# Two buffer pairs for the turned tokens of the experts, and two sequences per loop body

### What is the reference?

```python
def _L0_ffn_ref(hidden_states, w_gate, w1_e, w3_e, w2_e, w1_s, w3_s, w2_s):
    x = hidden_states.reshape(-1, H)
    weights, idx = _gate(x, w_gate)                 # sigmoid(x @ w_gate.T), grouped top 4 of 16
    combine = (jax.nn.one_hot(idx, E, dtype=x.dtype) * weights[..., None]).sum(1)
    g = jax.nn.silu(jnp.einsum('th,efh->tef', x, w1_e))
    u = jnp.einsum('th,efh->tef', x, w3_e)
    routed = jnp.einsum('tef,ehf,te->th', g * u, w2_e, combine)
    shared = _swiglu(x, w1_s, w3_s, w2_s)
    return (routed + shared).reshape(shape)

h = encoder(...)
h = h + attention(_layernorm(h))
h = h + _L0_ffn_ref(_layernorm(h), ...)
```

### Which lines change?

`yT_next`, the function `move` and its two semaphores are gone. Two pairs of buffers, `yT[0]` and `yT[1]`, take the turned tokens of even and odd sequences; the logits and the up projections read the pair that the turn wrote, and the first up projection waits for the second turn's low half (`yT_lo`). As the pair has to be known when the code is made, the loop has three trips of two steps each.

```diff
-        yT = pair("yT", [P, KD, T])
-        yT_next = pair("yT_next", [P, KD, T])
+        yT = [pair(f"yT{i}_", [P, KD, T]) for i in range(2)]
...
-            with eng.Fori(0, BATCH - 2) as v:
-                slots(v + 1, v, True, True, True)
-                end(v + 1, v, True, True, True)
-            slots(BATCH - 1, BATCH - 2, True, True, False)
...
+            with eng.Fori(0, BATCH // 2 - 1) as p:
+                for i in range(2):
+                    slots(2 * p + i + 1, 2 * p + i, 1 - i, True, True, True)
+                    end(2 * p + i + 1, 2 * p + i, 1 - i, True, True, True)
+            slots(BATCH - 1, BATCH - 2, 1, True, True, False)
...
-            def move(w):
-                wait(act_e, u_ps, 18 * w)
-                act_e.activation(yT[0][:, :, :], yT_next[0][:, :, :].bitcast(F32), ACT.Copy).then_inc(moved_hi, 1)
...
-            def move(w):
-                wait(dve, u_ps, 18 * w)
-                dve.tensor_copy(yT[1][:, :, :], yT_next[1][:, :, :].bitcast(F32)).then_inc(moved_lo, 1)
...
-                        pe.wait_ge(moved_hi, v + 1)
-                        pe.wait_ge(moved_lo, v + 1)
+                        pe.wait_ge(yT_lo, 2 * v + 2)
...
-                    m = passes(pe, bank[:, :], (hi[:, c:c + P], lo[:, c:c + P]), (yT[0][:, k, :], yT[1][:, k, :]),
+                    m = passes(pe, bank[:, :], (hi[:, c:c + P], lo[:, c:c + P]), (yT[par][0][:, k, :], yT[par][1][:, k, :]),
```

More of the change, by code:

```diff
@@ L930, in experts @@
         yT_ps, yT_hi, yT_lo = sem("yT_ps"), sem("yT_hi"), sem("yT_lo")
-        moved_hi, moved_lo = sem("moved_hi"), sem("moved_lo")
         gate_ps, gate_exp, gate_step = sem("gate_ps"), sem("gate_exp"), sem("gate_step")
@@ L958, in schedule @@
             begin()
-            slots(0, -1, True, False, True)
-            end(0, -1, True, False, True)
-            with eng.Fori(0, BATCH - 2) as v:
-                slots(v + 1, v, True, True, True)
-                end(v + 1, v, True, True, True)
-            slots(BATCH - 1, BATCH - 2, True, True, False)
-            end(BATCH - 1, BATCH - 2, True, True, False)
-            slots(BATCH, BATCH - 1, False, True, False)
-            end(BATCH, BATCH - 1, False, True, False)
+            slots(0, -1, 0, True, False, True)
+            end(0, -1, 0, True, False, True)
+            with eng.Fori(0, BATCH // 2 - 1) as p:
[3 more added lines that the diff above has]
+            slots(BATCH - 1, BATCH - 2, 1, True, True, False)
+            end(BATCH - 1, BATCH - 2, 1, True, True, False)
+            slots(BATCH, BATCH - 1, 0, False, True, False)
+            end(BATCH, BATCH - 1, 0, False, True, False)
         block = ctx.enter_context(nc.Block())
@@ L1094, in act_low, with slots @@
                 pool.tensor_tensor(lo[:, :], act_f[:, :], hi[:, :].bitcast(F32), ALU.subtract).then_inc(act_lo, 1)
-            def slots(w, v, attn, moe, more):
+            def slots(w, v, par, attn, moe, more):
                 for k in range(SLOTS):
@@ L1122, in begin @@
                 pool.wait_ge(hmask2_ready, 1)
-            schedule(pool, begin, slots, lambda w, v, attn, moe, more: None)
+            schedule(pool, begin, slots, lambda w, v, par, attn, moe, more: None)
         @block.scalar
@@ L1181, in oT_high, with yT_high @@
                 act_e.activation(oT[0][:, c, :], ps_o, ACT.Copy).then_inc(oT_hi, 1)
-            def yT_high(w, j):
+            def yT_high(w, par, j):
                 act_e.wait_ge(yT_ps, 2 * w + j + 1)
-                act_e.activation(yT_next[0][:, :, 2 * j * P:(2 * j + 2) * P], ps_yT, ACT.Copy).then_inc(yT_hi, 1)
-            def move(w):
-                wait(act_e, u_ps, 18 * w)
-                act_e.activation(yT[0][:, :, :], yT_next[0][:, :, :].bitcast(F32), ACT.Copy).then_inc(moved_hi, 1)
+                act_e.activation(yT[par][0][:, :, 2 * j * P:(2 * j + 2) * P], ps_yT, ACT.Copy).then_inc(yT_hi, 1)
             def gate_exp_of(w):
@@ L1207, in slots @@
                     if attn and k in (12, 15):
-                        yT_high(w, (k - 12) // 3)
+                        yT_high(w, par, (k - 12) // 3)
                     if attn and k == 16:
@@ L1222, in slots @@
                             xT_high(w + 1, 1)
-            def end(w, v, attn, moe, more):
-                if attn:
-                    move(w)
             def begin():
@@ L1231, in begin @@
                 xT_high(0, 1)
-            schedule(act_e, begin, slots, end)
+            schedule(act_e, begin, slots, lambda w, v, par, attn, moe, more: None)
         @block.vector
@@ L1330, in y_norm, with yT_low @@
                                   ALU.mult).then_inc(y_ready, 1)
-            def yT_low(w, j):
+            def yT_low(w, par, j):
                 dve.wait_ge(yT_hi, 2 * w + j + 1)
-                hi, lo = (yT_next[n][:, :, 2 * j * P:(2 * j + 2) * P] for n in range(2))
+                hi, lo = (yT[par][n][:, :, 2 * j * P:(2 * j + 2) * P] for n in range(2))
                 dve.tensor_tensor(lo, ps_yT, hi.bitcast(F32), ALU.subtract).then_inc(yT_lo, 1)
-            def move(w):
-                wait(dve, u_ps, 18 * w)
-                dve.tensor_copy(yT[1][:, :, :], yT_next[1][:, :, :].bitcast(F32)).then_inc(moved_lo, 1)
             def silu(v, e):
@@ L1448, in slots @@
                     if attn and k in (12, 15):
-                        yT_low(w, (k - 12) // 3)
+                        yT_low(w, par, (k - 12) // 3)
                     if moe:
@@ L1485, in slots, with end @@
                         gate(v, k + 3)
-            def end(w, v, attn, moe, more):
+            def end(w, v, par, attn, moe, more):
                 if moe:
                     add_expert(v, SLOTS - 2, 1, attn)
-                if attn:
-                    move(w)
-                if moe:
                     add_expert(v, SLOTS - 1, 0, attn)
-                if moe:
                     add_expert(v, SLOTS - 1, 1, attn)
@@ L1509, in _, with up @@
         def _(pe):
-            def up(v, e, which):
+            def up(v, par, e, which):
                 hi, lo = w_hi[:, e, :], w_lo[e % 3]
@@ L1651, in turn_y, with logits @@
                 turn(y, j, ps_yT).then_inc(yT_ps, 1)
-            def logits(w):
+            def logits(w, par):
                 pe.wait_ge(yT_lo, 2 * w + 2)
@@ L1657, in logits, with slots @@
                     for k in range(KD):
-                        m = passes(pe, ps_gate[:, i, :], (yT_next[0][:, k, sl], yT_next[1][:, k, sl]),
+                        m = passes(pe, ps_gate[:, i, :], (yT[par][0][:, k, sl], yT[par][1][:, k, sl]),
                                    (wg[0][:, k, :], wg[1][:, k, :]), k == 0, k == KD - 1)
                 m.then_inc(gate_ps, 1)
-            def slots(w, v, attn, moe, more):
+            def slots(w, v, par, attn, moe, more):
                 for k in range(SLOTS):
                     if moe:
-                        up(v, k, 0)
+                        up(v, 1 - par, k, 0)
                     if attn and k == 16:
-                        logits(w)
+                        logits(w, par)
                     if moe:
-                        up(v, k, 1)
+                        up(v, 1 - par, k, 1)
                     if attn and k in (12, 15):
```

### What does the profiler show before the change?

One profiled execution on the slowest core, in us unless ns is written; L12 is line 12 of the kernel. 1 busy time (PEld: TensorE's weight loads), 2 busy tenths in 40 slices (PEclk: granted clock), 3 DMA queues, 4 the chain that ended last, 5 costly groups with the idle time before them and its releaser, 6 DMA issues. The chain is left out here.

```text
span 2895.5 us, 60716 instructions
## 1 busy us (share of the span) xinstructions
PE 2706.2 (93%) x20768; PEld 2436.8 (84%) x20768; DVE 2238.1 (77%) x5394; ACT 1429.5 (49%) x3050; POOL 1532.3 (53%) x1290
## 2 busy tenths in 40 slices
PE   3999999999999999999999999569999999999989
PEld 3899989998999899989998998458887887888877
DVE  5777887788778877787778775368888888888876
ACT  2555545555555555555555553446364453636542
POOL 6555665556555655565556555545353352535432
PEclk8999999999999999999999999679999999999999
DMA  5100010001000100010000010432222212222222
GB/s 121 50 15 14 20 51 15 14 19 51 15 14 19 51 15 14 19 51 15 14 19 21 15 43 15 147 118 64 76 62 67 73 58 63 65 75 61 63 74 84
DMA packets 57391, 134.76 MB, mean 47 GB/s; under 512 B 7360, under 2 KB 22976, under 8 KB 57152
## 3 DMA queue, kind: packets, MB, share of 16 engines
q1 hardware_dynamic: 55616, 127.43, 13.5%
q0 software_dynamic: 1536, 4.20, 0.8%
HBM read 90.97 MB, written 15.47 MB: 37 GB/s over the span
## 5 line engine op out<-in xcount | busy, mean ns | idle before, releaser
L258 POOL TENSOR_TENSOR hid_lo<-hid,hid_hi 128x512 fp32r<-128x512 f32 x384 | 504.0, 1319 | 66.0 <-ACT hid_hi L349 62.1
L344 ACT ACTIVATE hid<-ps_hid,b 128x512 f32<-128x512 f32 x384 | 264.5, 689 | 442.5 <-PE ps_hid L36 408.0
L1094 POOL TENSOR_TENSOR e_act_lo<-e_act_f,e_act_hi 128x512 fp32r<-128x512 f32 x144 | 187.6, 1303 | 528.2 <-ACT e_act_hi L1149 524.8
L34 PE MATMUL ps_hid<-w_hi,hid_lo 128*128 128x256 f32 x1536 | 443.1, 288 | 3.0 <-POOL hid_lo L258 3.0
L36 PE MATMUL ps_hid<-w_hi,hid_hi 128*128 128x256 f32 x1536 | 435.5, 283 | 0.0
L35 PE MATMUL ps_hid<-w_lo,hid_hi 128*128 128x256 f32 x1536 | 435.3, 283 | 0.0
L280 POOL TENSOR_TENSOR rs<-ve,minus_half 128x1 f32<-128x1 f32 x192 | 131.5, 685 | 520.8 <-DVE ve L531 520.8
L34 PE MATMUL ps_hid<-h1T_hi,w_lo 128*128 128x512 f32 x768 | 309.6, 403 | 10.1 <-issue 7.7
L35 PE MATMUL ps_hid<-h1T_lo,w_hi 128*128 128x512 f32 x768 | 305.5, 398 | 0.0
L36 PE MATMUL ps_hid<-h1T_hi,w_hi 128*128 128x512 f32 x768 | 301.2, 392 | 0.0
L34 PEld LDWEIGHTS ps_hid<-w_hi,hid_lo 128*128 128x128 f32 x1536 | 295.9, 193 | 5.3 <-POOL hid_lo L258 3.5
(11 more groups left out here) (218 smaller groups left out, 7997.9 us busy)
## 6 DMA issues: line engine op xcount, KB each, us to landing
e_w_lo<-lower SPq DMA_DIRECT2D x144, 384.0 KB, 3.0
hraw<-state SPq DMA_DIRECT2D x48, 512.0 KB, 2.9
w_raw<-in_w SPq DMA_DIRECT2D x12, 1024.0 KB, 10.5
e_w_raw<-in_moe SPq DMA_DIRECT2D x18, 384.0 KB, 3.6
lower<-e_w_lo SPq DMA_DIRECT2D x18, 384.0 KB, 2.6
hidden<-state SPq DMA_DIRECT2D x8, 512.0 KB, 3.0
e_x<-hidden SPq DMA_DIRECT2D x8, 512.0 KB, 4.6
out<-e_acc SPq DMA_DIRECT2D x8, 512.0 KB, 5.0
```

The costliest lines, as they stand in the source:

```text
L34: pe.matmul(out, a[1], b[0], start=first, stop=False)
L258: pool.tensor_tensor(hid_lo[:, f, :], hid[f % 2][:, :], hid_hi[:, f, :].bitcast(F32), ALU.subtract).then_inc(hid_lo_ready, 1)
L344: act.activation(hid[f % 2][:, :], ps_hid[f % 2][:, :], ACT.Relu, bias=b1[:, f:f + 1]).then_inc(hid_ready, 1)
L1094: pool.tensor_tensor(lo[:, :], act_f[:, :], hi[:, :].bitcast(F32), ALU.subtract).then_inc(act_lo, 1)
```

### How fast was the old version?

| what | value |
| --- | --- |
| time, median of 3 runs | 2906.37 us (2903.96 to 2911.9) |
| profiled execution | 2897.27 us, its span 2895.5 us, mean granted clock 0.973 |
| TensorE matmul busy | 2706.2 us, 93% of the span |
| VectorE busy | 2238.1 us, 77% |
| ScalarE busy | 1429.5 us, 49% |
| GpSimd busy | 1532.3 us, 53% |

### Faster or slower?

The edit saved 0.6% of the run time.

The changed kernel takes 2890.71 us (median of 6 runs, 2887.61 to 2893.31) against 2905.91 us before (median of 6, 2903.63 to 2916.18): a ratio of 0.994, 95% interval 0.9923 to 0.9958, or 12 to 22 us less. The forecast was 2893 us with a range of 2886 to 2901, and faster.

A forecast was written before the change was run, and what follows sets the result against it. TensorE was taken to set the time in the experts stage. Three back edges fewer, at 4.6 us for one and about 4.2 us for others, gave 12 to 14 us, taken as 13: 2893 us, range 2886 to 2901.

The forecast's parts named there:

- three of five back edges go: Experts-stage loop: TensorE's 5 issue waits (13.1 us) are its back edges; two sequences per body leave 2, so 3 go.
- The price of an edge: Loop's back edge on TensorE: 4.6 us at 2184 us, about 4.2 us at the other edges.
- a gap without work: TensorE at a back edge, before its next matmul: 3.00 us put down to issue at 2184 us, 2.5 us at others.
- a slow start behind it: The twelve matmuls after the edge's gap: first ones take 0.63 instead of 0.40 us, costing 1.7 us.
- the 13 us of the forecast: Saving from three back edges fewer in the loop: 12 to 14 us, of which 13 was taken.
- the copies give nothing: Seam between sequences: ScalarE's and VectorE's copies are off the path, VectorE still waiting 0.68 us for TensorE; removal saves nothing.
- Nothing new to wait for: Seam between sequences: the turned tokens are ready two slots before it, so the change adds no wait.
- The seams inside did not stall for code: Opposing case: seams inside the doubled body stall, remaining edges cost twice; some 9 us more, 2915 us; slower had chance 0.05.

### Why was the prediction right?

**The cause is the loop's back edges, not the copies.** The forecast said that three of five back edges go and nothing else counts. With the loop changed alone and the copies kept the kernel took 2891.89 us, with both changes 2889.77 us in the same series, before 2907.31 us. With the copies taken out (all but the first) and the loop left as it was it took 2904.24 us, and its five issue waits stayed (14.8 us). With the change, TensorE's issue waits in front of the first gate matmul of a sequence fell from 13.1 us in 5 to 5.4 us in 2, and all that the three edges cost came to 13.0 us.

**The price of an edge was read rightly on the whole.** The forecast added a gap without work (2.5 to 3.0 us) and a slow start behind it (about 1.7 us) and came to 4.2 to 4.6 us. Call seam the stretch from the first query projection at the end of a sequence to the first key projection of the next. Over the five edges before, the seams of 11.38, 11.59, 11.36, 10.08 and 11.37 us lie 20.8 us above five clean ones of 7.0 us, 4.2 us each; with two edges the excess is 7.8 us. The difference, 13.0 us, is the 13 us of the forecast, which made 2893 us; 2890.71 us was measured. The second part of the price is TensorE's clock: in the 4.2 us behind the edge at 2184 us the granted clock was 0.66, and the first matmuls took 0.63 us instead of 0.40. The forecast read 1.43 us for it from its rows and went to 1.7 us without saying why. Over the five edges it was 1.5 us on average, and not the same at each: 1.6 to 1.9 us at four, and 0.6 us at the edge with the seam of 10.08 us, where the clock did not fall at all. Its window of TensorE (us, busy, matmuls, granted clock, DMA share, GB/s), from the first gate matmul to the key projection:

```profile
2440.69:2443.83 3.14, 3.01 (x12) 1.00 0.53 177
```

**That the copies give nothing was nearly right.** The forecast took this from VectorE, which waited 0.68 us for TensorE after its copy at the edge at 2184 us:

```profile
2184.22 0.87 DVE L1368 SCALAR_TENSOR_TENSOR e_acc<-e_ps_y,e_weight,e_acc 128x256 f32<-128x256 f32 x2 [0.68 <-PE e_ps_y L36]
```

With the loop alone changed, in a seam inside the body, VectorE's copy ran 2058.60 to 2059.76 us and TensorE passed from one sequence to the next without a gap; with and without copies such a seam takes 7.0 us. The times leave room for 2 to 3 us in favour of no copies. In the loop the medians are 2891.89 and 2889.77 us with two sequences per body, 2907.31 and 2904.24 us with one. In straight code the kernel takes 2872.41 us with copies and 2873.16 us without, but on two chips, and against the kernel before on the same chip it gains 31.9 and 34.2 us. No row shows this rest; it is not settled.

**Nothing new to wait for** held within the body, where the seam has no gap. At an edge VectorE also starts anew: its gate step began 3.23 us after its last work by the trace of the changed kernel (3.51 us before), put down to issue. At the edge at 2430 us it began 3.77 us late, and the gate matmuls of the second expert waited 1.0 us for VectorE.

**The seams inside did not stall for code**, the way in which the time could have gone up to 2915 us. Bodies of two and three sequences and six sequences in a row all have inner seams of 6.6 to 7.0 us, and the edges that are left have seams as before (11.7 and 10.1 us).

**What the forecast did not see** is that the rest of a sequence is not constant. The profiled execution before took 2897.27 us, less than each of the six timed ones. The pair of profiled executions differs by only 9.2 us (2895.5 to 2886.3 us of span) although the seams differ by 13.0 us, since in the same pair the six insides (from the first key projection of a sequence to the next query projection) are 3.7 us longer after, and the part behind the last seam is 2.2 us longer (206.2 against 204.0 us); up to the first key projection 2.1 us are won, so 13.0 - 3.7 - 2.2 + 2.1 = 9.2 us. The longer parts go with TensorE's clock behind the gate's logits, in slot 16: over the 7.3 us that begin there the granted clock was 0.77 or 0.78 in five of the last seven sequences after, and 0.77 in two of seven before; in the others it was 1.00. A sequence with the fall has an inside of about 116 us, one without it mostly of 114 us. In the kernel before, the windows of TensorE over this place in a long sequence are:

```profile
2419.00:2421.00 2.00, 2.00 (x15) 1.00 0.41 83
2421.00:2423.00 2.00, 2.00 (x20) 0.95 0.29 114
2423.00:2425.00 2.00, 2.00 (x6) 0.50 0.00 0
2425.00:2427.00 2.00, 2.00 (x12) 0.70 0.00 0
2427.00:2429.00 2.00, 2.00 (x17) 1.00 0.03 8
```

and in a short one of 114.1 us at the same place, in the same kernel:

```profile
2298.00:2300.00 2.00, 2.00 (x15) 1.00 0.00 0
2300.00:2302.00 2.00, 2.00 (x17) 1.00 0.03 8
2302.00:2304.00 2.00, 2.00 (x10) 1.00 0.60 197
```

It came in every kernel of the study, in two to five of the last seven sequences, so a single pair of profiles can be off by several microseconds, and the sum from the seams told more than the difference of the spans. The medians fell by 15.2 and 17.5 us, 2.2 and 4.5 us more than the 13.0 us of the seams; this rest lies within the interval of 12 to 22 us and has no cause that was shown.

**The edge does not explain all that straight code gives.** With no loop on the compute engines the kernel took 2873.16 us, 16.6 us less than with two edges, of which the seams account for 9.4 us between the two traces. Another 5.1 us lie inside the sequences, though the clock fell behind the logits in four of them there and in three with two edges: the shortest inside is 113.5 us in straight code and 114.0 to 114.3 us in each loop, whether it has five, two or one back edge. Behind the last seam, where the code is straight in every kernel, the kernel before and the one without a loop take 204.0 and 203.9 us, both without a fall of the clock there, so this difference too belongs to the code in the loop. Inside a sequence the two codes differ in their waits, which compare with a constant in straight code and with a register in the loop: VectorE runs some 170 register instructions per sequence in the loop and none in straight code. TensorE's waits point to VectorE. In a shortest inside of 114.07 us (three sequences per body) it waited 1.8 us for VectorE's sums, in one of 113.51 us (straight code, copies kept) 1.1 us. The rows of these two stretches (2311 to 2424.7 us and 2303.8 to 2417 us; us in total, times, longest), in this order:

```profile
PE e_ps_y L34 <- DVE e_acc L1369: 1.5, 3, 0.5
PE e_ps_s L34 <- DVE e_acc L1369: 0.3, 1, 0.3
...
PE e_ps_y L34 <- DVE e_acc L1368: 1.1, 2, 0.6
```

The register waits are the likely reason; they were not tried by themselves.

**What TensorE waits for at an edge** can be read from the transfers. The pages of the profiles count the packets of a queue of kind "instruction", 16,384 bytes each (queue: packets, MB, share). Here are its rows in the kernels with five, two, one and no back edge:

```profile
q8 instruction: 143, 2.34, 0.3%
q8 instruction: 135, 2.21, 0.3%
q8 instruction: 132, 2.16, 0.3%
q8 instruction: 129, 2.11, 0.3%
```

That is some three packets more for each back edge. One of them stands at the edge at 2184 us (window 2183.4 to 2187.8 us):

```profile
q8 instruction: 1, 0.02, 2.0%
```

By the trace's records TensorE's branch stands at 2183.35 us, this packet runs from 2184.39 to 2185.82 us, and the first gate matmul starts at 2187.80 us. At each of the 17 back edges in the six traces with a loop such a packet starts 0.9 to 1.0 us after the branch (once 1.5 us), and the matmul starts 1.9 to 2.2 us after the packet's end. A longer packet goes with a longer gap: 0.88 us with 2.50 us, 1.43 us with 3.00 us, and 2.14 us with the longest gap of all, 4.04 us; the one packet that started late went with a gap of 3.03 us. At the same seam behind the loop in the kernel before, where the branch is not taken, there is no such packet and no gap. So the wait follows the fetch of instructions; no run changed the fetch alone.

The Trainium skill says, in "Runtime: NRT & Kernel Launch", section "Instruction fetch mechanics", that a taken branch whose target isn't in the current window of two pages "forces a DMA fetch of the target page before execution can continue". The traces agree with this: TensorE idles for 2.5 to 3.0 us at each of the five edges before, with such a packet at each, VectorE for 3.51 us at the one at 2184 us, and neither does at the same seam in straight code.

### What carries over to other kernels?

Where the engine that sets the time shows an "issue" wait once per loop trip, compare the same stretch of work at a back edge and in straight code, up to the point where the clock is back at 1.00: here 11.4 against 7.0 us, of which the gap was only 2.5. Multiply by the edges that go. Judge a copy that goes with such a change by itself: here both copies ended (2183.55 us) before their reader's last other work (2184.8 us), and no row shows that they cost anything. If the code is small enough to write out, taking the last edges away can be worth more than the first: here 16.6 us for the last two, of which the edges themselves were 9.4, against 15 to 18 us for the first three. How much of the rest is the loop's register waits was not measured.

### What did the runs show of the hardware?

- A back edge of a long loop body (some 1,145 matmuls per sequence) costs TensorE a gap of 2.4 to 3.0 us (once 4.0 us) and VectorE one of 2.9 to 3.9 us. Bodies of one, two and three sequences had seams of the same 9.7 to 11.7 us at their edges, apart from one of 13.5 us, against 7.0 us without an edge.
- The gap goes with a fetch: a packet of 16,384 bytes of the instruction queue starts 0.9 to 1.0 us after the branch (once 1.5 us), and TensorE's next matmul starts 1.9 to 2.2 us after its end, at all 17 edges.
- Such a gap does not always bring the clock down. Behind 13 of the 17 edges the granted clock was 0.53 to 0.65 up to the key projection, behind four, with gaps of 2.48 to 2.72 us, it stayed at 1.00. Those four seams took 9.7 to 10.3 us, the others 11.0 to 13.5 us.
- The granted clock can fall to 1.2 GHz (0.50 over 2 us) while the profile shows TensorE busy 2.00 of 2.00 us. In the kernel before it fell at 2422.8 us, behind 22 of the 24 logit matmuls of 128x16, issued every 0.11 us; it came back by 2427 us and cost about 2 us. In the same execution other sequences of the same code had 1.00 throughout.
- Steps of the same work were 0.55 us shorter outside a loop than in it, with no back edge in either stretch.
